# Attention scores per head over 32 rows in a two-layer cross-attention and mixture-of-experts kernel

**Trace summary.** The page is one execution under the profiler, slowest core; times in us unless marked ns, Lnnn a source line. Parts: engine busy times, 40 slices in busy tenths (PEclk is TensorE's granted clock), DMA queues, the critical chain, the costliest instruction groups (busy, mean ns, idle before and its releaser), DMA issues. The chain is left out here.

```text
span 1670.2 us, 32445 instructions
## 1 busy us (share of the span) xinstructions
PE 1426.9 (85%) x8880; PEld 1255.1 (75%) x8881; DVE 1137.4 (68%) x2360; ACT 758.3 (45%) x1804; POOL 687.5 (41%) x838
## 2 busy tenths in 40 slices
PE   4589899898897599999985798988989976899996
PEld 2478788787786499989963687877878866788785
DVE  6477777777766665545565777787778675766665
ACT  2345445444434433333332675765576563333332
POOL 4234535644633522223242343564375345433333
PEclk8789999999997699999996799999999987899999
DMA  4211322322334767867741012223133146788785
GB/s 132 64 39 59 144 76 101 128 95 84 127 128 182 239 206 230 265 194 223 218 145 41 21 49 81 78 103 112 47 110 114 60 158 203 237 270 257 232 258 162
DMA packets 105027, 236.86 MB, mean 142 GB/s; under 512 B 20269, under 2 KB 20397, under 8 KB 104016
## 3 DMA queue, kind: packets, MB, share of 16 engines
q1 hardware_dynamic: 77840, 150.67, 29.9%
q0 software_dynamic: 27072, 84.77, 13.5%
HBM read 150.70 MB, written 100.56 MB: 150 GB/s over the span
## 5 line engine op out<-in xcount | busy, mean ns | idle before, releaser
L785 PEld LDWEIGHTS pA<-split 128*128 128x128 f32 x1872 | 244.8, 193 | 49.2 <-issue 40.1
L785 PE MATMUL pA<-split 128*128 x1872 | 257.1, 288 | 23.7 <-DVE split L1470 19.3
L668 PE MATMUL pW<-split 128*128 128x512 f32 x768 | 204.5, 420 | 2.8 <-DVE split L1207 2.8
L1470 DVE TENSOR_TENSOR split<-pA,split 128x512 fp32r<-128x512 f32 x156 | 107.5, 690 | 141.4 <-ACT split L1048 140.8
L810 PE MATMUL pW<-split 128*128 x702 | 200.7, 412 | 1.0 <-DVE split L1484 0.7
L629 PE MATMUL pW<-split 128*128 128x512 f32 x768 | 191.0, 399 | 11.2 <-DVE split L1233 11.2
L668 PEld LDWEIGHTS pW<-split 128*128 128x128 f32 x768 | 151.5, 204 | 33.9 <-DVE split L1207 3.6
L1644 POOL TENSOR_TENSOR plain<-plain,rden 128x1232 f32<-128x1232 f32 x64 | 144.2, 2252 | 79.1 <-DVE rden L1187 78.7
L1612 POOL TENSOR_SCALAR veps<-mv 128x1 f32<-128x1 f32 x128 | 30.8, 241 | 351.6 <-DVE mv L1151 285.8
L629 PEld LDWEIGHTS pW<-split 128*128 128x128 f32 x768 | 144.1, 192 | 40.4 <-DVE split L1233 13.1
L1223 DVE TENSOR_TENSOR split<-pA,split 103x512 fp32r<-103x512 f32 (+1 forms) x192 | 120.4, 683 | 53.3 <-ACT split L919 53.3
(11 more groups left out here) (160 smaller groups left out, 2496.0 us busy)
## 6 DMA issues: line engine op xcount, KB each, us to landing
plain<-first_slots SPq DMA_DIRECT2D x78, 264.0 KB
plain<-half_results SPq DMA_DIRECT2D x78, 260.0 KB
plain<-first_slots SPq DMA_DIRECT2D x78, 256.0 KB, 3.3
plain<-second_slots SPq DMA_DIRECT2D x78, 256.0 KB, 3.4
plain<-x SPq DMA_DIRECT2D x64, 256.0 KB, 3.1
plain<-x_after_layer SPq DMA_DIRECT2D x64, 256.0 KB, 2.9
raw<-L_up SPq DMA_DIRECT2D x16, 512.0 KB, 8.2
first_slots<-x SPq DMA_DIRECT2D x8, 520.0 KB, 6.0
```

The lines of the kernel that those rows point to most:

```text
L668: mm = pe.matmul(bank[:, :], wq[a][:, k, m * P:(m + 1) * P], xT[b][:, k, :], start=(k == 0 and i == 0), stop=(k == KD - 1 and i == 2))
L785: mm = pe.matmul(bank, xgT[u % 2][a][:, k, :], w_up[l][b][:, bass.ds(e * (KD * HID) + k * HID, HID)], start=(k == 0 and i == 0), stop=(k = ...
L1470: dve.tensor_tensor(xgT[u % 2][1], pA[:, u % 2, :].rearrange("p (k n) -> p k n", k=KD), f32(xgT[u % 2][0]), ALU.subtract).then_inc(S["xg_l ...
```

**Old kernel.**

| | before |
|---|---|
| median of three runs | 1669.23 us |
| the profiled execution's own time | 1672.04 us |
| its span | 1670.2 us |
| TensorE matmul busy (PE) | 1426.9 us, 85% |
| TensorE weight load busy (PEld, overlaps PE) | 1255.1 us, 75% |
| VectorE (DVE), ScalarE (ACT), GpSimd (POOL) busy | 68%, 45%, 41% |
| mean granted TensorE clock | 0.923 of full speed |

**Computes.**

```python
qh, kh, vh = (split(qp), split(kp), split(vp))       # 16 heads of HD = 32
attn = jnp.einsum('bhqd,bhkd->bhqk', qh, kh) * scale  # 77 keys for each token and head
attn = jax.nn.softmax(attn, axis=-1)
out = jnp.einsum('bhqk,bhkd->bhqd', attn, vh)
...
topk_vals, topk_idx = jax.lax.top_k(router_logits, TOP_K)   # after the attention of each layer
```

**Change tried.** The keys are kept once (`kT`, 32 rows of each head in its own partitions, 77 columns and one of padding), without zeros. The scores of a head are a matmul over its own 32 rows and 78 columns, four heads one after the other in four row groups and four banks: 48 matmuls for a tile in place of 12. Four copies and four subtractions make the keys' two parts in place of sixteen each. The prefix sums go through bank 3 of `pW`, behind the last reader of that bank, and the next user of the bank waits for them. The three copies of padding of a step are issued at three places of the step instead of at its end.

```diff
+KEYS2 = KEYS + 1
+BANK_OF_RANKS = 3
-        kbd = [split.take(BATCH, GROUPS, GK) for _ in range(2)]
+        kT = split.take(2, BATCH, GROUPS, KEYS2)
# wait_bank (TensorE)
-            n, back = UNITS.index(unit), 0
+            n, back = UNITS.index(unit) if unit in UNITS else len(UNITS) + BANK_OF_RANKS, 0
# SyncE, attention
+                        if l == 0 and sc and j < 3:
+                            fill_padding(t, (half_d, slot_d[1], slot_d[0])[j])
-                    if l == 0 and sc:
-                        fill_padding(t)
# TensorE, scores(j)
                         for g in range(GROUPS):
-                            if g == 3 and j == 0 and not (isinstance(t, int) and t + l == 0):
-                                pe.wait_ge(S["rank_done"], t + (NS + 1) * l)
+                            c = slice(g * KEYS2, (g + 1) * KEYS2)
                             for i, (a, b) in enumerate(PASSES):
-                                mm = pe.matmul(pA[:, g, 0:GK], qT[a][:, g, j * P:(j + 1) * P], kbd[b][:, row, g, :],
-                                               start=(i == 0), stop=(i == 2))
+                                for h in range(HPG):
+                                    r = slice(h * HD, (h + 1) * HD)
+                                    mm = pe.matmul(pA[:, h, c], qT[a][r, g, j * P:(j + 1) * P], kT[r, b, row, g, :],
+                                                   start=(i == 0), stop=(i == 2))
# TensorE, values(h)
+                            if h == 1 and BANK[unit] == BANK_OF_RANKS:
+                                pe.wait_ge(S["rank_done"], t + (NS + 1) * l)
# TensorE, ranks()
-                        pfx = pA[:, 3, 0:(ST + 1) * 2 * E]
+                        wait_bank(pe, "ranks", t, l)
+                        pfx = pW[BANK_OF_RANKS][:, 0:(ST + 1) * 2 * E]
# ScalarE, prepare
-                    for h in range(HPG):
-                        r = slice(h * HD, (h + 1) * HD)
-                        act.activation(kbd[0][r, :, g, h * KEYS:(h + 1) * KEYS], k_one[r, g, :, :], ACT.Copy
-                                       ).then_inc(S["k_hi"], 1)
+                    act.activation(kT[:, 0, :, g, 0:KEYS], k_one[:, g, :, :], ACT.Copy).then_inc(S["k_hi"], 1)
# VectorE, prepare
-                dve.memset(f32(kbd_low), 0.0).then_inc(S["k_low_zero"], 1)
-                    for h in range(HPG):
-                        dve.wait_ge(S["k_hi"], GROUPS * HPG * l + g * HPG + h + 1)
-                        ...
-                        dve.tensor_tensor(kbd[1][r, :, g, c], k_one[r, g, :, :], f32(kbd[0][r, :, g, c]), ALU.subtract
-                                          ).then_inc(S["k_lo"], 1)
+                    dve.wait_ge(S["k_hi"], GROUPS * l + g + 1)
+                    dve.tensor_tensor(kT[:, 1, :, g, 0:KEYS], k_one[:, g, :, :], f32(kT[:, 0, :, g, 0:KEYS]), ALU.subtract
+                                      ).then_inc(S["k_lo"], 1)
# VectorE, softmax_top(j): the scores are read head by bank
-                        ps = pA[:, :, 0:GK].rearrange("p g (h k) -> p g h k", k=KEYS)
+                        ps = pA[:, :, 0:GROUPS * KEYS2].rearrange("p h (g k) -> p g h k", k=KEYS2)[:, :, :, 0:KEYS]
# VectorE, place()
-                        pfx = pA[:, 3, 0:(ST + 1) * 2 * E].rearrange("p (j k e) -> p j k e", k=2, e=E)
+                        pfx = pW[BANK_OF_RANKS][:, 0:(ST + 1) * 2 * E].rearrange("p (j k e) -> p j k e", k=2, e=E)
```

More of the change, by code:

```diff
@@ L123, in build @@
         wo = [split.take(KD, D) for _ in range(2)]
-        kbd = [split.take(BATCH, GROUPS, GK) for _ in range(2)]
-        kbd_cols = BATCH * GROUPS * GK
-        kbd_high = split.t[:, split.at - 2 * kbd_cols:split.at - kbd_cols]
-        kbd_low = split.t[:, split.at - kbd_cols:split.at]
+        at = split.at
+        kT = split.take(2, BATCH, GROUPS, KEYS2)
+        split.at = at + 2 * BATCH * GROUPS * GK
         vbd = [split.take(BATCH, GROUPS, NCH, P) for _ in range(2)]
@@ L253, in build @@
         for s in ("const_a", "const_ready", "sel_set", "sel_made", "wk_loaded", "wv_loaded", "wq_loaded", "wo_loaded", "bias_loaded", "wq_hi", "wq_lo", "wo_hi",
-                  "wo_lo", "k_zero", "k_low_zero", "k_ready", "k_scaled", "k_hi", "k_lo", "v_ready", "v_biased", "v_hi", "v_split", "v_spread", "v_lo",
+                  "wo_lo", "k_padded", "k_ready", "k_scaled", "k_hi", "k_lo", "v_ready", "v_biased", "v_hi", "v_split", "v_spread", "v_lo",
                   "stats1", "var1", "eps1", "rstd1_ready", "shift1_ready", "shift2_ready", "xn_ready", "xt_ready", "xt_hi", "xt_lo", "q_ready", "q_hi",
@@ L409, in prepare, with fill_padding @@
                 sp.dma_start(gate[:, :, :], io[p + "gate"]).then_inc(S["bias_loaded"], 16)
-            def fill_padding(e):
+            def fill_padding(e, rows):
                 flat = io["x"].rearrange("t d -> (t d)")
[L414 to L417, removed]
+                n = P * rows.shape[1]
+                sp.dma_start(rows.rearrange("r d -> (r d)")[bass.ds(e * ROWS * rows.shape[1], n)].rearrange("(a b) -> a b", a=16),
+                             flat[0:n].rearrange("(a b) -> a b", a=16)).then_inc(S["padded"], 16)
             def attention(l):
@@ L582, in prepare @@
                 pe.wait_ge(S["sel_made"], l + 1)
-                pe.wait_ge(S["k_lo"], GROUPS * HPG * (l + 1))
+                pe.wait_ge(S["k_lo"], GROUPS * (l + 1))
                 for b in range(BATCH):
@@ L597, in attention @@
                 pe.wait_ge(S["const_ready"], 1)
-                pe.wait_ge(S["k_lo"], GROUPS * HPG * (l + 1))
+                pe.wait_ge(S["k_lo"], GROUPS * (l + 1))
+                pe.wait_ge(S["k_padded"], l + 1)
                 pe.wait_ge(S["v_lo"], BATCH * NCH * (l + 1))
@@ L850, in prepare @@
                     act.wait_ge(S["k_scaled"], GROUPS * l + g + 1)
-                    if g == 0:
-                        act.wait_ge(S["k_zero"], l + 1)
-                    for h in range(HPG):
-                        r = slice(h * HD, (h + 1) * HD)
-                        act.activation(kbd[0][r, :, g, h * KEYS:(h + 1) * KEYS], k_one[r, g, :, :], ACT.Copy
-                                       ).then_inc(S["k_hi"], 1)
+                    act.activation(kT[:, 0, :, g, 0:KEYS], k_one[:, g, :, :], ACT.Copy).then_inc(S["k_hi"], 1)
                 for w, part, stage in (("wq", wq, stage_q), ("wo", wo, stage_o)):
@@ L1104, in prepare @@
                                       bk_c[:, g:g + 1], SCALE, ALU.add, ALU.mult).then_inc(S["k_scaled"], 1)
-                dve.wait_ge(S["k_low_zero"], l + 1)
                 for g in range(GROUPS):
-                    for h in range(HPG):
-                        dve.wait_ge(S["k_hi"], GROUPS * HPG * l + g * HPG + h + 1)
-                        r = slice(h * HD, (h + 1) * HD)
-                        c = slice(h * KEYS, (h + 1) * KEYS)
-                        dve.tensor_tensor(kbd[1][r, :, g, c], k_one[r, g, :, :], f32(kbd[0][r, :, g, c]), ALU.subtract
-                                          ).then_inc(S["k_lo"], 1)
+                    dve.wait_ge(S["k_hi"], GROUPS * l + g + 1)
+                    dve.tensor_tensor(kT[:, 1, :, g, 0:KEYS], k_one[:, g, :, :], f32(kT[:, 0, :, g, 0:KEYS]), ALU.subtract
+                                      ).then_inc(S["k_lo"], 1)
                 dve.wait_ge(S["wv_loaded"], 16 * (KD + 1) * (l + 1))
-                dve.wait_ge(S["k_lo"], GROUPS * HPG * (l + 1))
+                dve.wait_ge(S["k_lo"], GROUPS * (l + 1))
                 for b in range(BATCH):
@@ L1589, in prepare @@
                           ).then_inc(S["token_set"], 1)
-                pool.memset(f32(kbd_high), 0.0).then_inc(S["k_zero"], 1)
+                pool.memset(f32(kT[:, :, :, :, KEYS:KEYS2]), 0.0).then_inc(S["k_padded"], 1)
                 pool.memset(f32(sel[0:KEYS, :]), 1.0).then_inc(S["sel_set"], 1)
```

**Estimate beforehand.** The prediction took TensorE as the nearest thing to a bound in the attention stretches, busy 219 of 250 and 289 of 320 us. Its sum was 1669 - 25 (scores) - 9 (keys) + 15 (routing sums) = 1650 us, range 1618 to 1745.

**Outcome.** Change in run time: +0.46%.

The changed kernel takes 1676.56 us (median of ten runs, 1671.36 to 1679.85); the kernel before, measured beside it, 1668.43 us (ten runs). The ratio is 1.0046, with a 95% interval of 1.0029 to 1.0062: 8 us slower. The profiled execution took 1672.36 us, with a span of 1670.6 us.

What follows compares the result with a forecast made beforehand.

Steps and rivals of the forecast that it cites:

- the 25 us that the shorter scores were to save: Attention scores on TensorE: 0.5 us less a tile, 32 us over 64 tiles, 25 counted because the step also waits for VectorE.
- the keys' 9 us: VectorE's key preparation, sixteen subtractions cut to four: some 4 us saved in the second layer and 5 in the first.
- The routing sums, put at 15 us: Sums and scores wait for VectorE's pW reads: at most 1.2 us in some 26 steps, 31 us, partly hidden.
- if the four heads run side by side, loads included, a tile costs about 1.43 us: A tile's scores, heads on disjoint rows and in different banks: about 12 x 119 ns, against 1.94 us before.
- Moving the padding copies changes nothing I can price.: Padding copies issued at three places of the step: no gain or loss entered in the sum.
- The serial weight loads: Scores' 48 weight loads one after another: 5.7 us a tile, perhaps 200 us showing, about 1850 us; chance one in five.
- the 1690 us for a cost of issue: Scores' halfway case: weight loads side by side but each instruction paying its own issue, ending near 1690 us.

**Why the prediction was wrong.**

The prediction was 1650 us, 1.1% faster; the kernel takes 1676.56 us, 0.5% slower. The time lies inside the range of 1618 to 1745, but on the other side of no change.

The main cause of the slower time is the place of the routing sums. Held in bank 3, they wait until VectorE has read that bank. TensorE then stands idle for 2.2 us in place of 0.8 before the sums of ten steps, short matmuls follow, and the granted clock falls to 1.2 GHz behind each of the ten, for 57 us together where the kernel before had none. With the sums in bank 0, and nothing else altered, the kernel took 1657.85 us. That is 22 us less, counted as all such differences here by the ratios to the kernel before, which ran beside each (1.0046 and 0.9914). With bank 3 kept and the idle time filled with useless matmuls it took 1663.5 us (0.9950), 16 us less than the changed kernel (by the two intervals some 12 to 20) though nothing started earlier, so most of the 22 us came through the clock. Between the first and the last routing sum of the two layers there are 178 us at half clock in the changed kernel, 137 with bank 0 and 153 with the idle time filled. Half of the differences, 20 and 12 us, is about what the clock can give.

The largest miss of the sum is another, the 25 us that the shorter scores were to save. Scores and keys were put at 34 us of gain and gave 3 at best, and it was the scores' part that failed, as the keys' 9 us can be seen in the trace. The routing sums, put at 15 us, cost 22. A gain of 12 us that the prediction left at nothing, from the padding copies, hid part of both.

**The scores: if the four heads run side by side, loads included, a tile costs about 1.43 us, "of which I count 25".** The first half held: 48 matmuls, each with its weight load, take 1.54 us, where 12 took 1.94. The Trainium skill, "TensorE: Matmul & The Clock Gate", section "Part 3: Packing small matmuls — row/col tiling", says that weight loads overlap with running matmuls of another row group. The trace agrees: the 48 loads of the tile at 236.10 us are done in 1.45 us, inside the 1.54 us of its matmuls.

```profile
236.07 1.45 PEld L620 LDWEIGHTS pA<-split 32*128 32x128 f32 x48 [0.43 <-issue]
```

The second half failed, in two ways. First, it priced the group and not the stretch from the work in front of it to the work behind it. In the kernel before, a tile without a wait looks like this:

```profile
245.11 0.60 PE L641 MATMUL pW<-ident,plain 128*128 128x128 f32 x4
245.46 1.94 PE L618 MATMUL pA<-split 128*128 128x308 f32 x12
247.24 2.88 PE L629 MATMUL pW<-split 128*128 128x512 f32 x12
```

and in the changed kernel:

```profile
246.24 0.60 PE L643 MATMUL pW<-ident,plain 128*128 128x128 f32 x4
246.76 1.54 PE L620 MATMUL pA<-split 32*128 32x78 f32 x48
248.23 3.02 PE L631 MATMUL pW<-split 128*128 128x512 f32 x12
```

From the start of the transposes to the end of the projection it is 250.12 - 245.11 = 5.01 us before and 251.25 - 246.24 = 5.01 us after. The scores begin 0.52 us after the transposes' start in place of 0.35, and the projection takes 3.02 us in place of 2.88; the rest is overlap with the next group that the short form lacks (1.47 us from start to start in a row of 1.54, where it was 1.78 in 1.94). It is so in the whole trace: over the 39 tiles at full clock that lie between transposes and a projection, the median from the last transpose's start to the projection's end is 4.72 us before and, over 39 as well, 4.69 after. That is 0.03 us a tile where the prediction had 0.5. The Trainium skill, "TensorEngine Tiling (Array Packing)", section "Key Properties", says that changing the tiling mode drains the TensorE, and the two lost pieces, 0.17 us in front of the scores and 0.14 us in the projection, fit.

Second, the new scores lower the clock even without the wait. With the sums in bank 0 in both, new scores and keys against old ones, the two layers took 787.4 us against 774.6 from the first routing sum to the last, with 137 us at half clock against 88, and the granted clock of the whole program was 0.907 to 0.913 in all runs against 0.925 to 0.934. The medians are 1657.85 us against 1657.61, ratios 0.9914 and 0.9930: 3 us of gain inside the noise, not 25 + 9. With the sums in bank 3 in both, the new scores and keys cost 7 us (1.0046 against 1.0002). Why matmuls over 32 rows bring more half clock is open; with 128 columns in place of 78 it was 130 us for 137.

**"The preparation falls from sixteen subtractions to four", 9 us.** This held. The first scores start 4.0 us earlier, and the second layer's stretch from keys to scores is 7.5 us shorter, 11.5 us in all (9.9 us with the sums in bank 0, against the old keys). It is not seen in the end: with the sums in bank 0 the attention steps take 13 us more between the first and last routing sums in the profiled executions, and the clock is lower from the first steps on (0.50 in place of 0.77 from 80 to 95 us), a cost that the prediction did not name.

**The routing sums' wait, "with part of it hidden I take 15".** It was the right suspect, with a wrong count and a wrong mechanism. The prediction counted some 26 steps; the trace has 16 sums, ten of which wait longer (a layer has 8 steps, and not the 16 that the description of the kernel gives it). Ten times 1.4 us is 14 us at most as plain delay. The measured price was 22 us with the new scores, most of it through the clock, and 12 us with the old ones. That 15 lies between the two is luck.

**"Moving the padding copies changes nothing I can price."** This was the largest gain in the change, 12 us. The kernel with old scores, moved padding and sums in bank 0 has a ratio of 0.9930, with the whole difference in the first layer, the only one that copies padding. The padding was not moved alone, so that rests on this reading of the traces. A row that pointed at it was in the trace before: VectorE waited 23.6 us in the first layer for scatters to land (14.8 with the copies spread). The clock is part of the gain here too: the layer has 59 us at half clock before and 32 with the copies spread.

So the sum was 1669 - 25 - 9 + 15 = 1650, and as measured it is 1669 - 12 (padding) - 3 (scores and keys, with the sums in bank 0) + 22 (bank 3, with the new scores) = 1676. Taken in the other order, bank 3 costs 12 with the old scores and the new scores and keys then cost 7: the two changes make each other dearer, and no fixed price fits either. The serial weight loads, given one chance in five, did not come. Their 1850 us lay outside the range, and the 1690 us for a cost of issue stood there without a sum.

**What to carry to other kernels.**

Price a shorter group of matmuls from the group in front of it to the end of the group behind it: a change of the tiled form can take at its edges what it gives inside. Then read the granted clock of the whole stretch, which a new form of matmul can lower by itself. Before moving an intermediate to another bank, look when that bank's last reader ends, and take the bank whose reader ended long ago; here one digit was worth 22 us. Idle time of TensorE in front of short matmuls can be paid again in the clock of the work behind it, so read the granted clock of the stretch behind a new wait, and not the wait alone.

**What the runs showed of the hardware.**

- 48 matmuls of 32 rows and 78 columns, with 48 weight loads of 32 x 128, in four row groups: 1.54 us at 2.4 GHz; of 128 columns: 1.56 us. The 12 of 128 rows and 308 columns took 1.94 us. Between transposes and a projection the saving came to 0.03 us a tile.
- With the scores in row groups the granted clock of the whole program was lower in every run, at either bank: 0.907 to 0.913 against 0.925 to 0.934, and 0.897 to 0.907 against 0.918 to 0.928.
- An idle time of 2.2 us before the sums was followed by half clock in ten of ten steps when 1.54 us of scores in row groups came next (57 us), and in four of ten when 1.94 us of scores over 128 rows came next (14 us). With 0.8 us idle it was two of ten (six of ten with 128 columns) and none of ten.
- Useless matmuls in that idle time made a kernel 16 us faster, with 40 us less half clock behind the ten sums and 25 us less between the first and the last sums of the layers.
- Where three direct copies of padding were issued in 2 us, a scatter behind them held VectorE for 3.50 us; where one stood in their place, 1.53 us.
